# Next key weights' split behind the row copies; output transposes, projection and queries one step on, in the banks of the maxima

## Chip, core and metric

The kernel runs on one core of one Trainium2 chip. The metric is the device time of one execution in microseconds; the median of three runs is 523.71 us (523.55 to 523.9). Inputs and outputs are in the chip's HBM. The core's engines are TensorE (PE), VectorE (DVE), ScalarE (ACT), GpSimd (POOL) and SyncE (SP), which here only issues DMA transfers.

## The reference

A block of a perceiver: cross attention of 256 latents to 4096 context tokens, then causal self attention, then a mixture of experts. Nearly all of the time goes to the cross attention, and only this is touched by the change.

```python
def heads(t):                       # 16 heads of 64
    b, s, _ = t.shape
    return t.reshape(b, s, H, D).transpose(0, 2, 1, 3)
q = heads(x @ Wq)                   # x: 1 x 256 x 256, after a layernorm
k = heads(context @ Wk)             # context: 1 x 4096 x 192
v = heads(context @ Wv)
scores = jnp.einsum('bhid,bhjd->bhij', q, k) * scale
attn = jax.nn.softmax(scores, axis=-1)
out = jnp.einsum('bhij,bhjd->bhid', attn, v)
out = out.transpose(0, 2, 1, 3).reshape(x.shape[0], x.shape[1], INNER)
return out @ Wo + bo                # added to x
```

## The kernel before, in words

**Pairs and steps.** The 16 heads are taken as 8 pairs (PAIRS). A pair has 32 steps (TILES) of 128 context tokens. In a step TensorE makes the scores of 128 tokens against the 256 latents of both heads (scores, lines 1142 and 1143), ScalarE takes the exponential twice out of PSUM, as float32 (probs, line 535) and as float16 (probs_hi, line 540), and GpSimd makes the rest of the split (probs_lo, line 490). TensorE weighs the values with the hi part of two steps back (line 1158) and with the lo part of four steps back (line 1168). There are two score banks, so scores of step t wait until ScalarE is through with step t - 2.

**Turns.** While the last 24 steps of one pair run, the next pair is prepared: queries (lines 1044 to 1053), eight chunks of keys (line 1072), maxima of the scores per latent (max_scores, line 1101, reduced by VectorE at line 717), and eight groups of values (line 1087). Such a stretch and the following eight steps (HEAD) of the new pair are a turn; there are seven, written out one after the other in each engine's queue. Before them stands a beginning in which the first pair is prepared, after them a last stage with steps 8 to 31 of the eighth pair, then self attention and experts.

**Splits.** Operands of the products are float16 in two parts. For the weights of keys and values VectorE makes kv_hi (line 666) and kv_lo (line 668) from kv_raw. For a next pair the key half (columns 0 to 255) is split in step 27, as soon as the last key products are done (K_SPLIT_STEP), the value half in step 6 of the new pair (V_SPLIT_STEP).

**The end of a turn on VectorE.** After step 31: stack_rows copies two rows of negative maxima, which TensorE's max_rows (line 1110) made in the bank max_b[0], into q_both (lines 776 and 777); the values of group 6; take_output reads the weighed sums of the old pair (line 784). Then normalise (lines 790 to 798), values of group 7, take_transposed (line 802), the value weights' split, add_output (line 807). The first scores of the new pair wait for the row copies (q_stacked).

**The outputs.** The normalised outputs of a pair are transposed by TensorE in step 5 of the new pair (transpose_output, line 1178) into kv_b[0], copied by VectorE, and projected in step 6 (project_output, line 1188) into kv_b[1]; VectorE adds them to xs (x_added). In step 8 the queries of the pair after it are made in kv_b[1] (line 1052), which wait for that addition, and VectorE takes them out in split_queries (lines 702 to 710: q_nat twice, then q_pad twice). kv_b[0] and kv_b[1] are the banks in which the chunks of keys and the groups of values are made, max_b[0] and max_b[1] those of the maxima. The transposes, the projection and the queries are in float32.

**SyncE's queue.** Per turn it waits for x_added and loads o_raw, waits for the splits and loads kv_raw, waits for the queries and loads q_raw, then copies the keys into k_st as they are made (restack).

Of the kernel before, what the change touches and what calls it, by code (L numbers as in the profile page):

```python
# [39 lines left out]
P = 128  # L40
N = 256
NQ = N // P
D = 256
# [38 lines left out]
IDENT_CONSTS, ZERO_CONSTS, QK_CONSTS, ALL_CONSTS = 6, 9, 11, 20  # L82
MAX_UNITS = float(np.array([MAX_UNIT] * 2, np.float16).view(np.float32)[0])
STACK_STEPS = (9, 10)
K_SPLIT_STEP, V_SPLIT_STEP = 27, 6
HI_LAG, LO_LAG = 2, 4
DVE_TURN = 3
O_COLS = 2 * HD + 1
# [9 lines left out]
def build(nc, x, ctx_main, ctx_tail, w_kv, w_q, w_o, bo, w_sq, w_sk, w_sv, w_proj, router_w,  # L98
          router_b, w1, w3, w2, out):
    with ExitStack() as stack:  # L100
# [551 lines left out]
        def _(dve):  # L652
# [77 lines left out]
            def prepare(n, t, odd):  # L730
                if t == Q_STEP:
                    split_queries(n)
                maxes = MAX_STEP <= t < MAX_STEP + MAXES // 2
                if maxes:
                    part_max(n, 2 * (t - MAX_STEP))
                if K_STEP <= t < K_STEP + CHUNKS:
                    c = t - K_STEP
                    sl = tokens(CHUNK * c, CHUNK)
                    dve.wait_ge(k_hi_ready, n * CHUNKS + c + 1)
                    dve.wait_ge(restacked[c // 2], n * 96)  # L740
                    dve.scalar_tensor_tensor(k_lo[:, sl], kv_b[c % 2][:, :], 1.0 / W_SCALE, k_hi[:, sl],  # L741
                                             ALU.mult, ALU.subtract).then_inc(k_lo_ready, 1)
                if t in STACK_STEPS:
                    stack_queries(n, odd, STACK_STEPS.index(t))
                if t - 1 in V_STEPS:
                    values(n, V_STEPS.index(t - 1))
                if maxes:
                    part_max(n, 2 * (t - MAX_STEP) + 1)
                if t == M4_STEP:
                    maxima(n)  # L750
                if t == K_SPLIT_STEP and n < PAIRS - 1:
                    split_weights(n + 1, 0, wk_split, n * (CHUNKS + GROUPS) + CHUNKS)

            def values(n, g):

# [43 lines left out]

            def take_transposed(p):  # L800
                dve.wait_ge(o_transposed, p)
                dve.tensor_copy(o_norm_t[:, :], kv_b[0][:, 0:N]).then_inc(o_norm_t_ready, 1)

            def add_output(p):
                dve.wait_ge(wo_ready, p)
                dve.wait_ge(x_added, p)
                dve.tensor_tensor(xs[:, :, :].rearrange("p h d -> p (h d)"), kv_b[1][:, :],
                                  xs[:, :, :].rearrange("p h d -> p (h d)"), ALU.add).then_inc(x_added, 1)

            def finish(p, t):  # L810
                if t == 2:
                    normalise(p)
                if t == 3:
                    values(p, GROUPS - 1)
                if t == 5:
                    take_transposed(p)
                if t == V_SPLIT_STEP and p < PAIRS - 1:
                    split_weights(p + 1, 2 * P, wv_split, (p + 1) * (CHUNKS + GROUPS))
                if t == 7:
                    add_output(p)  # L820

            split_ctx(0)
            split_queries(0, False)
# [21 lines left out]
            def turn(p, odd):  # L845
                for t in range(HEAD, TILES):
                    prepare(p + 1, t, 1 - odd)
                stack_rows(p + 1, 1 - odd)
                values(p + 1, GROUPS - 2)
                take_output(p)  # L850
                for t in range(HEAD):
                    finish(p + 1, t)
# [2 lines left out]
                turn(p, p % 2)  # L855

            for t in range(HEAD, TILES):
                n = (PAIRS - 1) * TILES + t + 1
                if of_dve(t):
                    dve.wait_ge(probs_ready, n)  # L860
                    dve.wait_ge(hi_weighed, n - PROBS)
                    dve.tensor_copy(probs_hi[:, t % PROBS, :], probs[:, t % PROBS, :]).then_inc(hi_dve_ready, 1)
                wait_hi(dve, PAIRS - 1, t, True)
                wait_lo(dve, PAIRS - 1, t - PROBS, True)
                dve.wait_ge(lo_weighed, n - PROBS)
                dve.tensor_tensor(probs_lo[:, t % PROBS, :], probs[:, t % PROBS, :], probs_hi[:, t % PROBS, :],
                                  ALU.subtract).then_inc(lo_dve_ready, 1)
# [152 lines left out]
        def _(pe):  # L1020
# [23 lines left out]
            def queries(n, former=True):  # L1044
                pe.wait_ge(q_loaded, n * 16 + 16)
                if former:
                    pe.wait_ge(x_added, n)
                    wait_values(0, n)
                else:
                    pe.wait_ge(xt_ready, 1)  # L1050
                for c in range(DC):
                    ins = pe.matmul(kv_b[1][:, 0:N], q_raw[:, c, :], xt[:, c, :], start=(c == 0), stop=(c == DC - 1))
                ins.then_inc(q_ready, 1)
# [37 lines left out]
            def max_scores(n, j, former=True):  # L1091

                h, a, c = j % 2, (j // 2) % 2, j // 4
                if a == 0 and h == 0:
                    pe.wait_ge(k_hi_ready, n * CHUNKS + c + 1)
                if j == 0:
                    pe.wait_ge(q_padded, n * 2 + 2)
                banks = max_banks(former)
                if j >= len(banks) or former:
                    pe.wait_ge(max_taken, n * MAXES + j - len(banks) + 1)  # L1100
                pe.matmul(banks[j % len(banks)][:, :], q_pad[:, a, h * P:(h + 1) * P], k_hi[:, tokens(CHUNK * c, CHUNK)],  # L1101
                          start=True, stop=True).then_inc(max_ready, 1)
# [10 lines left out]

            def prepare(n, t, weigh_former):
                maxes = MAX_STEP <= t < MAX_STEP + MAXES // 2
                if t == Q_STEP:
                    queries(n)
                if maxes:
                    max_scores(n, 2 * (t - MAX_STEP))
                if K_STEP <= t < K_STEP + CHUNKS:  # L1120
                    keys(n, t - K_STEP)
                if t in V_STEPS:
                    values(n, V_STEPS.index(t))
                weigh_former()
                if maxes:
                    max_scores(n, 2 * (t - MAX_STEP) + 1)
                if t == ROWS_STEP:
                    max_rows(n)
# [41 lines left out]
                                        start=False, stop=(t == TILES - 1 and h == NQ - 1))  # L1170
                ins.then_inc(lo_weighed, 1)

            def transpose_output(p, last_values):

                pe.wait_ge(o_norm_ready, p)
                wait_values(-1, last_values)
                for h in range(NQ):
                    ins = pe.transpose(kv_b[0][:, h * P:(h + 1) * P], o_norm[:, h, :, :].rearrange("p a n -> p (a n)"),
                                       ident[:, :])
                ins.then_inc(o_transposed, 1)  # L1180

            def project_output(p, last_values):

                pe.wait_ge(o_norm_t_ready, p)
                wait_values(0, last_values)
                pe.wait_ge(o_loaded, p * 16)
                for h in range(NQ):
                    ins = pe.matmul(kv_b[1][:, h * D:(h + 1) * D], o_norm_t[:, h * P:(h + 1) * P], o_raw[:, :],  # L1188
                                    start=True, stop=True)
                ins.then_inc(wo_ready, 1)  # L1190

# [25 lines left out]
            for t in range(HEAD):  # L1217
                scores(0, 0, t, True)
                if t == 1:
                    values(0, GROUPS - 2, False)  # L1220
                if t == 3:
                    values(0, GROUPS - 1, False)
                if t >= HI_LAG:
                    weigh_hi(0, t - HI_LAG, True)
                if t >= LO_LAG:
                    weigh_lo(0, t - LO_LAG)
# [6 lines left out]
            def turn(p, odd):  # L1233
                for t in range(HEAD, TILES):
                    scores(p, odd, t)
                    prepare(p + 1, t, lambda: weigh(p, t))
                scores(p + 1, 1 - odd, 0)
                weigh_hi(p, TILES - 2)
# [2 lines left out]
                for t in range(1, HEAD):  # L1241
# [5 lines left out]
                    if t == 2:  # L1247
                        weigh_lo(p, TILES - 1)
                        values(p + 1, GROUPS - 1)
                    if t == 5:  # L1250
                        transpose_output(p + 1, p + 2)
                    if t == 6:
                        project_output(p + 1, p + 2)
                    if t == 3:
                        weigh_hi(p + 1, 0)
                    if t >= 3:
# [5 lines left out]
                turn(p, p % 2)  # L1262
            for t in range(HEAD, TILES):
                scores(PAIRS - 1, 1, t, last=True)
                weigh(PAIRS - 1, t, True)
            weigh_hi(PAIRS - 1, TILES - 2, last=True)
            weigh_hi(PAIRS - 1, TILES - 1, last=True)
            for t in range(TILES - LO_LAG, TILES):
                weigh_lo(PAIRS - 1, t, True)
            keep_warm(34, max_b[1])  # L1270
            transpose_output(PAIRS, PAIRS)
            keep_warm(12, max_b[1])
            pe.wait_ge(o_norm_t_ready, PAIRS)
            pe.wait_ge(o_loaded, PAIRS * 16)
            for h in range(NQ):
# [8 lines left out]
                ins.then_inc(done, 1)  # L1284


            keep_warm(36, max_b[1])
            for h in range(NQ):
                tile_transposes(bank[h], xn, h, xn_ready, 3 + h, xt_psum)
            keep_warm(10, max_b[1])  # L1290
# [171 lines left out]
```

## Time and profile before

| | |
|---|---|
| median of 3 runs | 523.71 us |
| profiled execution | 523.76 us |
| its span | 521.7 us |
| TensorE busy | 497.4 us (95%) |
| VectorE busy | 409.7 us (79%) |
| ScalarE busy | 384.6 us (74%) |
| GpSimd busy | 310.6 us (60%) |
| granted TensorE clock | 1.0 throughout |

The span runs from the first instruction to the last; the time of the execution has about 2.1 us more around it. Busy times are sums over instructions; a matmul's end is modelled and overlaps the next start, so where TensorE's order is read closely, the distances from start to start count. Idle time of an engine only matters where another one waits for it in the end, which is what the chain of waits and the lanes in order of time show.

### The profile page before, as it was taken

How to read it: one execution, taken by the hardware profiler on the slowest of the kernel's cores; microseconds unless marked ns; L12 is line 12 of the kernel's file. 1: busy time of each engine (PE TensorE's matmuls, PEld its weight loads, DVE VectorE, ACT ScalarE, POOL GpSimd, SP SyncE). 2: the span in 40 equal slices, each digit the busy share in tenths (PEclk: the TensorE clock that was granted, in tenths of full speed). 3: DMA queues.
4: the chain of work that ended last, by engine and by line, in shares of the span. 5: the costliest groups of instructions: out<-in, count | busy, mean ns of one | idle time of the engine just before them, and what ended most of it. 6: DMA issues, size and time to landing. Idle time of an engine off the chain costs nothing.

```text
span 521.7 us, 15267 instructions
## 1 busy us (share of the span) xinstructions
PE 497.4 (95%) x5677; PEld 390.8 (75%) x5678; DVE 409.7 (79%) x741; ACT 384.6 (74%) x730; POOL 310.6 (60%) x279
## 2 busy tenths in 40 slices
PE   4988899999999999999999999999999999989997
PEld 3547568876888688868886888678867888856796
DVE  6994988778877887788778887888688758768774
ACT  3678767887788778977897788778877899427511
POOL 8687746885679567856785679557956780000000
PEclk9999999999999999999999999999999999999999
DMA  8967941315042413241324133312332230000000
GB/s 223 226 145 195 277 110 36 89 43 121 22 92 53 115 26 84 64 103 27 82 75 93 32 76 88 79 44 64 99 68 56 62 73 2 2 1 2 1 1 20
DMA packets 25193, 40.07 MB, mean 77 GB/s; under 512 B 4528, under 2 KB 9392, under 8 KB 25136
## 3 DMA queue, kind: packets, MB, share of 16 engines
q1 hardware_dynamic: 25136, 39.23, 30.9%
q8 instruction: 45, 0.74, 0.6%
q14 instruction: 12, 0.10, 0.1%
HBM read 13.79 MB, written 0.26 MB: 27 GB/s over the span
## 4 chain that ended last, share of the span: by engine, by line
PE 77%; DVE 16%; issue 4%; ACT 2%; DMA 1%; POOL 0%; another core or an unknown queue 0%; DVEq 0%; ACTq 0%
PE bank L1087 12%; PE bank L1072 11%; PE bank L1142 10%; PE bank L1101 9%; PE bank L1158 9%; PE bank L1143 9%; PE bank L1168 5%; DVE max_part L717 4%; PE bank L1374 3%; DVE kv_hi L666 3%; DVE v L757 2%; PE bank L1382 1%; DVE ctx_lo L691 1%; PE bank L1319 1%; PE bank L1188 1%
## 5 line engine op out<-in xcount | busy, mean ns | idle before, releaser
L490 POOL TENSOR_TENSOR probs_lo<-probs,probs_hi 128x512 f16<-128x512 f32 x232 | 269.8, 1176 | 112.6 <-ACT probs_hi L540 108.8
L535 ACT ACTIVATE probs<-bank 128x512 f32<-128x512 f32 x256 | 155.2, 606 | 51.7 <-PE bank L1143 40.4
L717 DVE TENSOR_REDUCE max_part<-bank 128x1 f32<-128x512 f32 x256 | 165.8, 684 | 17.0 <-PE bank L1101 17.0
L540 ACT ACTIVATE probs_hi<-bank 128x512 f16<-128x512 f32 x248 | 149.8, 604 | 0.0
L1142 PE MATMUL bank<-q_both,k_st 128*128 128x256 f16 x512 | 125.8, 273 | 5.3 <-DVE q_both L777 3.2
L1143 PE MATMUL bank<-q_both,k_st 128*128 128x256 f16 x512 | 125.6, 273 | 0.0
L1158 PE MATMUL bank<-v,probs_hi 128*128 128x129 f16 x1024 | 99.2, 220 | 0.4 <-ACT probs_hi L540 0.3
L1101 PE MATMUL bank<-k_hi,q_pad 128*128 128x512 f16 x256 | 93.9, 378 | 2.5 <-DVE max_part L717 2.2
L1158 PEld LDWEIGHTS bank<-v,probs_hi 128*128 128x128 f16 x1024 | 76.9, 98 | 22.8 <-ACT probs_hi L540 0.5
L1168 PE MATMUL bank<-v,probs_lo 128*128 128x65 f16 x1024 | 70.9, 193 | 0.0
L1143 PEld LDWEIGHTS bank<-q_both,k_st 128*128 128x128 f16 x512 | 49.9, 98 | 16.2
L757 DVE SCALAR_TENSOR_TENSOR v<-bank,v 128x512 f16<-128x512 f32 x58 | 39.6, 682 | 27.7 <-ACT v L565 27.7
L1142 PEld LDWEIGHTS bank<-q_both,k_st 128*128 128x128 f16 x512 | 49.6, 97 | 13.2 <-ACT probs_hi L540 5.8
L1087 PE MATMUL bank<-kv_hi,ctx_st 128*128 128x128 f16 x256 | 56.1, 219 | 0.0
L1087 PE MATMUL bank<-kv_lo,ctx_st 128*128 128x128 f16 x256 | 56.1, 219 | 0.0
L1087 PE MATMUL bank<-kv_lo,ctx_hi 128*128 128x128 f16 x256 | 56.0, 219 | 0.0
L1087 PE MATMUL bank<-kv_hi,ctx_lo 128*128 128x128 f16 x256 | 56.0, 219 | 0.0
L1087 PE MATMUL bank<-kv_hi,ctx_hi 128*128 128x128 f16 x256 | 56.0, 219 | 0.0
L741 DVE SCALAR_TENSOR_TENSOR k_lo<-bank,k_hi 128x512 f16<-128x512 f32 x56 | 38.7, 692 | 21.2 <-ACT k_hi L554 21.1
L1168 PEld LDWEIGHTS bank<-v,probs_lo 128*128 128x128 f16 x1024 | 53.8, 97 | 0.2
L565 ACT ACTIVATE v<-bank 128x512 f16<-128x512 f32 x64 | 38.7, 605 | 14.4 <-PE bank L1087 14.3
L554 ACT ACTIVATE k_hi<-bank 128x512 f16<-128x512 f32 x64 | 38.3, 598 | 13.9 <-PE bank L1072 9.1
(183 smaller groups left out, 771.8 us busy)
## 6 DMA issues: line engine op xcount, KB each, us to landing
k_st<-k_hi SPq DMA_DIRECT2D x128, 128.0 KB, 2.3
k_st<-k_lo SPq DMA_DIRECT2D x64, 128.0 KB, 2.3
kv_raw<-in_w_kv SPq DMA_DIRECT2D x9, 256.0 KB, 2.9
w_sb<-in_w SPq DMA_DIRECT2D x1, 1280.0 KB, 12.7
q_raw<-in_w_q SPq DMA_DIRECT2D x9, 128.0 KB, 2.5
probs<-in_ctx_main SPq DMA_DIRECT2D x2, 512.0 KB, 6.3
probs<-in_ctx_tail SPq DMA_DIRECT2D x4, 256.0 KB, 7.5
v<-in_ctx_main SPq DMA_DIRECT2D x2, 512.0 KB, 11.3
```

The source lines that it names most:

```text
L490: pool.tensor_tensor(probs_lo[:, t % PROBS, :], probs[:, t % PROBS, :], probs_hi[:, t % PROBS, :], ALU.subtract).then_inc(lo_ready, 1)
L535: act.activation(probs[:, t % PROBS, :], score_b[t % 2][:, :], ACT.Exp).then_inc(probs_ready, 1)
L540: act.activation(probs_hi[:, t % PROBS, :], score_b[t % 2][:, :], ACT.Exp).then_inc(hi_ready, 1)
L717: dve.tensor_reduce(max_part[:, j % 4, j // 4:j // 4 + 1], banks[j % len(banks)][:, :], AX_X, ALU.max).then_inc(max_taken, 1)
L757: dve.scalar_tensor_tensor(v_part(g, 0), kv_group(g), 1.0 / W_SCALE, v_part(g, HD), ALU.mult, ALU.subtract).then_inc(v_lo_ready, 1)
L1072: ins = pe.matmul(kv_b[c % 2][:, :], w[:, at:at + P], data[:, tokens(CHUNK * c, CHUNK)], start=(s == 0), stop=(s == 4))
L1087: ins = pe.matmul(kv_b[g % 2][:, j * P:(j + 1) * P], data[:, tokens(P * (GROUP * g + j), P)], w[:, at:at + P], start=(s == 0), stop=(s == 4))
L1101: pe.matmul(banks[j % len(banks)][:, :], q_pad[:, a, h * P:(h + 1) * P], k_hi[:, tokens(CHUNK * c, CHUNK)], start=True, stop=True).then_in ...
L1142: pe.matmul(o, k_st[:, one, sl], q_stack(odd)[:, one, :], start=True, stop=False)
L1143: ins = pe.matmul(o, k_st[:, two, sl], q_stack(odd)[:, two, :], start=False, stop=True)
L1158: ins = pe.matmul(out_b[a][:, h * O_COLS:(h + 1) * O_COLS], probs_hi[:, t % PROBS, at:at + P], v[:, t, a, 0:O_COLS], start=(t == 0 and h = ...
L1168: ins = pe.matmul(out_b[a][:, h * O_COLS + HD:(h + 1) * O_COLS], probs_lo[:, t % PROBS, at:at + P], v[:, t, a, HD:O_COLS], start=False, st ...
```

## The change

It does four things. The key weights' split for the pair after the next leaves step 27 and goes behind the two row copies at the end of the 24 steps, ahead of group 6's values. The output transposes go from step 5 to step 6 and into max_b[1]. The projection goes from step 6 of a pair to its step 8 and into max_b[0]; its addition to xs goes from the end of step 7 on VectorE to step 8, behind split_queries (for the last one to step 10 of the last stage). The queries go from step 8 to step 7, the ones of the first turn too. Waits follow: the queries no longer wait for x_added, the first maxima do; transposes and projection no longer wait for values taken.

```diff
-K_SPLIT_STEP, V_SPLIT_STEP = 27, 6
+V_SPLIT_STEP = 6
+T_STEP, NEXT_Q_STEP, O_STEP = 6, 7, 8
@@ VectorE, prepare
                 if t == Q_STEP:
                     split_queries(n)
+                if t == O_STEP and n > 1:
+                    add_output(n - 1)
...
-                if t == K_SPLIT_STEP and n < PAIRS - 1:
-                    split_weights(n + 1, 0, wk_split, n * (CHUNKS + GROUPS) + CHUNKS)
@@ VectorE, take_transposed and add_output
-                dve.tensor_copy(o_norm_t[:, :], kv_b[0][:, 0:N]).then_inc(o_norm_t_ready, 1)
+                dve.tensor_copy(o_norm_t[:, :], max_b[1][:, 0:N]).then_inc(o_norm_t_ready, 1)
...
-                dve.tensor_tensor(xs[:, :, :].rearrange("p h d -> p (h d)"), kv_b[1][:, :],
+                dve.tensor_tensor(xs[:, :, :].rearrange("p h d -> p (h d)"), max_b[0][:, :],
@@ VectorE, finish
-                if t == 5:
+                if t == T_STEP:
                     take_transposed(p)
                 if t == V_SPLIT_STEP and p < PAIRS - 1:
                     split_weights(p + 1, 2 * P, wv_split, (p + 1) * (CHUNKS + GROUPS))
-                if t == 7:
-                    add_output(p)
@@ VectorE, turn
                 stack_rows(p + 1, 1 - odd)
+                if p + 2 < PAIRS:
+                    split_weights(p + 2, 0, wk_split, (p + 1) * (CHUNKS + GROUPS) + CHUNKS)
                 values(p + 1, GROUPS - 2)
@@ VectorE, last stage
             for t in range(HEAD, TILES):
+                if t == O_STEP + 2:
+                    add_output(PAIRS - 1)
@@ TensorE, queries, max_scores, prepare
                 if former:
-                    pe.wait_ge(x_added, n)
                     wait_values(0, n)
...
                 if j == 0:
                     pe.wait_ge(q_padded, n * 2 + 2)
+                    if former:
+                        pe.wait_ge(x_added, n)
...
-                if t == Q_STEP:
-                    queries(n)
@@ TensorE, transpose_output and project_output (their values waits go, the banks change)
-                wait_values(-1, last_values)
...
-                    ins = pe.transpose(kv_b[0][:, h * P:(h + 1) * P], o_norm[:, h, :, :].rearrange("p a n -> p (a n)"),
+                    ins = pe.transpose(max_b[1][:, h * P:(h + 1) * P], o_norm[:, h, :, :].rearrange("p a n -> p (a n)"),
...
-                wait_values(0, last_values)
...
-                    ins = pe.matmul(kv_b[1][:, h * D:(h + 1) * D], o_norm_t[:, h * P:(h + 1) * P], o_raw[:, :],
+                    ins = pe.matmul(max_b[0][:, h * D:(h + 1) * D], o_norm_t[:, h * P:(h + 1) * P], o_raw[:, :],
@@ TensorE, the first eight steps, turn, last stage
+                if t == NEXT_Q_STEP:
+                    queries(1)
...
                     scores(p, odd, t)
+                    if t == O_STEP and p > 0:
+                        project_output(p)
...
-                    if t == 5:
-                        transpose_output(p + 1, p + 2)
-                    if t == 6:
-                        project_output(p + 1, p + 2)
+                    if t == T_STEP:
+                        transpose_output(p + 1)
+                    if t == NEXT_Q_STEP and p + 2 < PAIRS:
+                        queries(p + 2)
...
                 scores(PAIRS - 1, 1, t, last=True)
+                if t == O_STEP:
+                    project_output(PAIRS - 1)
```

The small products that only keep TensorE busy after the last stage change from max_b[1] to max_b[0], as the last transposes now use max_b[1].

## Rows read from the trace of the kernel before

**Rows 1.** The page's chain that ended last; the list of waits: us, times, longest.
```profile
PE 77%; DVE 16%; issue 4%; ACT 2%; DMA 1%; POOL 0%; another core or an unknown queue 0%; DVEq 0%; ACTq 0%
...
PE bank L1142 <- DVE q_both L777: 3.2, 6, 0.5
...
PE bank L1072 <- DVE q_nat L704: 1.1, 1, 1.1
```

**Rows 2.** TensorE in order of time: start us, us, instruction, idle before, releaser.
```profile
150.51 0.28 PE L1110 MATMUL bank<-ident_h,neg_max 128*1 128x128 f16 x4
...
152.19 0.28 PE L1168 MATMUL bank<-v,probs_lo 128*128 128x65 f16 x4
153.00 0.27 PE L1142 MATMUL bank<-q_both,k_st 128*128 128x256 f16 x1 [0.53 <-DVE q_both L777]
...
156.24 0.28 PE L1168 MATMUL bank<-v,probs_lo 128*128 128x65 f16 x4
```

**Rows 3.** VectorE in order of time, same stretch.
```profile
148.80 1.26 DVE L666 TENSOR_SCALAR kv_hi<-kv_raw 128x256 f16<-128x256 f32 x1
150.09 1.26 DVE L668 SCALAR_TENSOR_TENSOR kv_lo<-kv_raw,kv_hi 128x256 f16<-128x256 f32 x1
151.28 0.68 DVE L757 SCALAR_TENSOR_TENSOR v<-bank,v 128x512 f16<-128x512 f32 x1
...
152.44 0.41 DVE L777 CAST q_both<-bank 1x256 f16<-1x256 f32 x1
155.73 0.69 DVE L757 SCALAR_TENSOR_TENSOR v<-bank,v 128x512 f16<-128x512 f32 x1 [2.88 <-ACT v L565]
```

**Rows 4.** ScalarE in order of time, same stretch.
```profile
149.50 0.63 ACT L565 ACTIVATE v<-bank 128x512 f16<-128x512 f32 x1
...
151.86 0.59 ACT L540 ACTIVATE probs_hi<-bank 128x512 f16<-128x512 f32 x1
```

**Rows 5.** The seventh turn, all engines in order of time.
```profile
416.45 0.59 ACT L540 ACTIVATE probs_hi<-bank 128x512 f16<-128x512 f32 x1
...
416.77 0.28 PE L1168 MATMUL bank<-v,probs_lo 128*128 128x65 f16 x4
417.10 0.28 PE L1142 MATMUL bank<-q_both,k_st 128*128 128x256 f16 x1
...
423.45 0.28 PE L1142 MATMUL bank<-q_both,k_st 128*128 128x256 f16 x1
```

**Rows 6.** GpSimd in order of time around the split of the key weights.
```profile
147.53 3.55 POOL L490 TENSOR_TENSOR probs_lo<-probs,probs_hi 128x512 f16<-128x512 f32 x3 [1.21 <-ACT probs_hi L540]
151.43 4.68 POOL L490 TENSOR_TENSOR probs_lo<-probs,probs_hi 128x512 f16<-128x512 f32 x4 [0.36 <-ACT probs_hi L540]
```

**Rows 7.** TensorE in order of time, steps 5 to 9 of the pair.
```profile
159.34 0.28 PE L1142 MATMUL bank<-q_both,k_st 128*128 128x256 f16 x1
...
159.78 0.38 PE L1178 MATMUL bank<-ident,o_norm 128*128 128x128 f32 x2
160.00 0.39 PE L1158 MATMUL bank<-v,probs_hi 128*128 128x129 f16 x4
...
160.35 0.27 PE L1142 MATMUL bank<-q_both,k_st 128*128 128x256 f16 x1
...
163.23 1.03 PE L1052 MATMUL bank<-xt,q_raw 128*128 128x256 f32 x4
...
164.44 0.27 PE L1142 MATMUL bank<-q_both,k_st 128*128 128x256 f16 x1
```

**Rows 8.** ScalarE in order of time, hi parts of steps 4 and 5.
```profile
159.64 0.62 ACT L540 ACTIVATE probs_hi<-bank 128x512 f16<-128x512 f32 x1
...
160.60 0.65 ACT L540 ACTIVATE probs_hi<-bank 128x512 f16<-128x512 f32 x1
```

**Rows 9.** VectorE in order of time, from the queries to the first key chunk.
```profile
164.29 0.42 DVE L702 TENSOR_SCALAR q_nat<-bank 128x256 f16<-128x256 f32 x1 [1.57 <-PE bank L1052]
...
166.94 0.69 DVE L741 SCALAR_TENSOR_TENSOR k_lo<-bank,k_hi 128x512 f16<-128x512 f32 x1 [0.35 <-ACT k_hi L554]
```

More of the change, by code:

```diff
@@ L1171, in weigh_lo, with transpose_output, project_output @@
                 ins.then_inc(lo_weighed, 1)
-            def transpose_output(p, last_values):
+            def transpose_output(p):
                 pe.wait_ge(o_norm_ready, p)
-                wait_values(-1, last_values)
                 for h in range(NQ):
-                    ins = pe.transpose(kv_b[0][:, h * P:(h + 1) * P], o_norm[:, h, :, :].rearrange("p a n -> p (a n)"),
+                    ins = pe.transpose(max_b[1][:, h * P:(h + 1) * P], o_norm[:, h, :, :].rearrange("p a n -> p (a n)"),
                                        ident[:, :])
                 ins.then_inc(o_transposed, 1)
-            def project_output(p, last_values):
+            def project_output(p):
                 pe.wait_ge(o_norm_t_ready, p)
-                wait_values(0, last_values)
                 pe.wait_ge(o_loaded, p * 16)
                 for h in range(NQ):
-                    ins = pe.matmul(kv_b[1][:, h * D:(h + 1) * D], o_norm_t[:, h * P:(h + 1) * P], o_raw[:, :],
+                    ins = pe.matmul(max_b[0][:, h * D:(h + 1) * D], o_norm_t[:, h * P:(h + 1) * P], o_raw[:, :],
                                     start=True, stop=True)
@@ L1269, in _ @@
                 weigh_lo(PAIRS - 1, t, True)
-            keep_warm(34, max_b[1])
-            transpose_output(PAIRS, PAIRS)
-            keep_warm(12, max_b[1])
+            keep_warm(34, max_b[0])
+            transpose_output(PAIRS)
+            keep_warm(12, max_b[0])
             pe.wait_ge(o_norm_t_ready, PAIRS)
@@ L1284, in tile_transposes @@
                 ins.then_inc(done, 1)
-            keep_warm(36, max_b[1])
+            keep_warm(36, max_b[0])
             for h in range(NQ):
```

## The prediction

> **What bounds the kernel now.** I read the chain of work that ended last first. Three quarters of it are TensorE and a sixth is VectorE [rows 1], so TensorE in its written order sets the time, and VectorE enters where TensorE must wait for it. The list of waits says where: the first scores of a new pair wait for the copies of the rows into q_both, six times, half a microsecond each [rows 1]. Six of the seven turns from one head pair to the next have this wait, and the lanes repeat from turn to turn, so one turn read closely stands for all. I take the turn whose pair begins at 153.00 us, and read TensorE, VectorE, ScalarE and GpSimd over the same stretch, adding up start to start, because the engine pipelines its matmuls and the ends shown overlap the next start.
>
> TensorE's lane shows the last group of lo products at 152.19 and the next scores at 153.00, 0.81 us later, where a hi and a lo group together take 0.35 elsewhere (160.00 to 160.35) [rows 2, 7]. So over half a microsecond is lost. VectorE's lane gives the reason. It runs kv_hi and kv_lo of the next key weights from 148.80 for 2.5 us, then the values of group 5, then the two row copies, whose second ends at 152.85 [rows 3]. All that these later ones need was there long before: ScalarE's half of group 5 ended at 149.50 + 0.63 = 150.13 [rows 4], and the products that make the rows start at 150.51 [rows 2].
>
> **The key weights' split behind the copies.** What is removed: 1.26 + 1.26 us of VectorE ahead of the copies [rows 3]. Group 5 then starts at about 150.17 and ends near 150.8, the rows are in PSUM by then (150.51 + 0.28), and two copies of the 0.41 shown, 0.45 apart, end near 151.8, well before TensorE is through with the step before. What is late next: the first scores also wait until ScalarE has emptied the bank two steps back, an exponential from 151.86 to 152.45 [rows 4]. With 0.06 us from such an end to the start that it releases (417.04 to 417.10, next paragraph), they start at 152.51. Gain 0.49 us.
>
> This can be seen without the change: the seventh turn has no following pair and so no split. There the same lo group at 416.77 is followed by scores at 417.10, 0.33 us later where the other turns take 0.81, and ScalarE's exponential ended at 416.45 + 0.59 = 417.04, just before [rows 5]. 0.81 less 0.33 is 0.48. So I take 0.48 us for each of six turns, 2.88 us. The following steps shift as a whole: from these scores to the sixth scores of the pair are 6.34 us with the split (153.00 to 159.34) and 6.35 in the seventh turn (417.10 to 423.45) [rows 2, 5, 7].
>
> Where the split goes: behind it stand group 6's values, which now wait 2.88 us for ScalarE until 155.73 [rows 3]. The split now runs from 151.8 to 154.3 and group 6 is asked for at 155.24. The cover is 0.9 us; if the split took longer than that, the read-out of the outputs behind it would be late. No one needs the split weights before the next turn's first key products, 10 us on.
>
> GpSimd works back to back there, and its lo part of step 31 must be there when TensorE asks for it, now at 156.24 [rows 2], after the change at 155.75. A run of three with the split inside takes 3.55 us, 1.18 each; a run of four without it 4.68, 1.17 each [rows 6]. The split costs GpSimd nothing to speak of, and the third of the four ends at 154.9: 0.8 us to spare.
>
> By the Trainium skill ("SBUF — State Buffer", section "SBUF: two separate sides") VectorE and GpSimd share a port pair as an exclusive lock, and whichever starts first holds it for its whole instruction. That would allow a GpSimd that stands still for both split instructions; the trace agrees on VectorE's side only.
>
> **Output transposes, projection and queries in other steps.** Nothing is added or removed on TensorE: two fp32 transposes (0.22 us, 159.78 to 160.00), the projection and the queries (0.86 us each: 164.44 less 163.23 is 1.21, of which the two weighing groups are 0.35) [rows 7]. What changes is which short steps hold them. A step with scores 0.44 and weighing 0.35 alone is 0.79 us of TensorE, while ScalarE needs 0.96 (two exponentials, 159.64 to 160.60 from hi to hi) [rows 8]. So an empty step makes TensorE wait, and a step with extra work is covered. Before, the extras are in steps 5 (transposes), 6 (projection), 8 (queries); after, in 6, 7 and 8. Step 5 becomes empty. In the old clock: scores 5 at 159.34, plus 0.79 is 160.13, but scores 6 need the hi part of step 4, 159.64 + 0.62 = 160.26, plus 0.06: 160.32. The transposes so far filled this hole nearly wholly (scores 6 at 160.35) [rows 7]. Then step 6 is 1.01 us: scores 7 at 161.33; they need the hi part of step 5 at 160.60 + 0.65 = 161.25, plus 0.06, which is just met [rows 8]. Step 7 with the queries is 1.65: scores 8 at 162.98. Step 8 with the projection is 1.65: scores 9 at 164.63. Today they are at 164.44 [rows 7]. That costs 0.19 us in each of the same six turns, 1.14 us.
>
> In the seventh turn there are no queries to move. Steps 6 and 8 pay a hole of about 0.18, today steps 9 and 10 do: the last stage there goes at ScalarE's pace anyway. I take zero, with 0.2 either way. Before the first turn the queries go one step up too and fill a hole (0.2 us), but there TensorE later waits 1.1 us for VectorE's q_nat, which comes out of a chain that the change doesn't touch [rows 1]: zero again.
>
> **VectorE after the move.** With the gain of 0.49 taken off, scores 6 start at 159.83 (160.32 in the old clock), the transposes run from 160.27, and the copy to o_norm_t starts near 160.7. With 0.42 for it, as for the row copies, and 1.26 for both instructions of the value weights' split, that ends at 163.6. The queries are ready by 162.3 (scores 7 at 160.84, plus 0.44, 0.86 and some 0.2), so the idle 1.57 us before q_nat goes [rows 9]. From q_nat to the end of q_pad are 2.30 us (166.94 - 0.35 - 164.29), the addition of the output now stands behind them (0.68 us, as the other reads of a whole bank, e.g. group 6's 0.69 [rows 3]): 166.6. The first k_lo is due at 166.94 less the shift of 0.30, 166.64 [rows 9]. Even so it is just in time. On SyncE's queue the load of o_raw waits for this addition, some 3 us later than now, and behind it stand the kv_raw and q_raw loads and the restacking of the keys, which waits for the second k_lo two steps on; nobody needs those weights before the end of the turn. The wait that moves from the queries to the first maxima stands about 2 us before that product's turn. The banks of the maxima are idle in these steps, so other banks cost nothing.
>
> **Sum.** -2.88 + 1.14 = -1.74 us. The profiled execution took 523.76 us (span 521.7 and 2.1 around it), 0.05 above the median: 522.0 us for either, 0.33% less.
>
> **The rivals.** (1) The hole in step 5 costs nothing: ScalarE is earlier there than reckoned. Without the loss it is 523.7 - 2.9 = 520.8. For it: ScalarE's times in a run of short steps vary by 0.05 (0.62 and 0.65) [rows 8]. Against: that is a quarter of the hole. Chance 0.12. (2) The wait only changes its place: the split, now right before group 6 and the read-out, runs past 155.2 because GpSimd is busy without a break, and the first weighing of the new pair waits for the read-out. From 0.9 us over its 2.5 on, each 0.1 us costs 0.6 us in all; with 0.2 us of it, or with a second hole in the short steps, it is 523.2. For it: the kv_hi and kv_lo of 1.26 each are already slowed by GpSimd. Against: they have the same neighbour today. Chance 0.20. (3) Slower: VectorE gets into the turn late. The addition stands behind q_pad now, and in the key steps VectorE has little air. If k_lo 0 comes more than 1.2 us late (its 0.35 of idle time, and what the second k_lo and the first maximum have after it), TensorE waits as in the first turn, where it lost 1.1 us at q_nat [rows 1]: six times 1.1 is 6.6, giving 528.6. My late reckoning has it just in time, so 0.04. (4) Slower too: GpSimd stands still for both split instructions, 2.5 us less 0.8 to spare, 1.7 us in six turns, about 532; the run of three in [rows 6] speaks against it: 0.02. This one is what the Trainium skill's lock would do at its hardest.
>
> **How the numbers follow.** Forecast 0.62, rivals 0.12, 0.20, 0.04 and 0.02. The range takes in the forecast, the first rival's 520.8 and the second's 523.2, with 0.2 for the unsettled ends: 520.6 to 523.4. A measurement of this kernel can tell 0.2%, 1.05 us, from none, so faster means below 522.66: forecast, first rival and a fifth of the second, 0.78. The rest of the second is no difference, 0.16. Slower 0.06.
>
> **What would show it.** In the changed profile the wait of the first scores for q_both is gone and one for ScalarE's exponential of 0.2 us stands there, in all seven turns; kv_hi and kv_lo lie between the row copies and group 6; scores 6 come 0.98 us after scores 5; the turns are 0.3 us shorter each. It is wrong if scores 0 still start 0.8 us after the last lo group, if a wait for the read-out or for a maximum appears, or if the turns keep their length.

## The result and the profile after

The changed kernel takes 522.39 us in the median (521.49 to 523.95), the kernel before 523.97 beside it; the ratio is 0.9963 with a 95% interval of 0.9951 to 0.9976. A second comparison (e12 below) gave 0.9975 (0.9963 to 0.9987). The two intervals overlap from 1.3 to 1.9 us of gain. Forecast were 522.0 us and a gain of 1.74. Two executions stand far from all others and count in no ratio: one of e3 at 847.16 us, with a granted clock of 0.557, and one of the kernel before, in the comparison of e1 to e4, at 2866.81 us.

The page of the changed kernel, sections 1 and 4. The chain of waits has lost nearly half of its VectorE share, against [rows 1].

```profile
PE 499.5 (96%) x5677; PEld 390.9 (75%) x5678; DVE 411.2 (79%) x741; ACT 383.5 (74%) x730; POOL 312.9 (60%) x279
...
PE 86%; DVE 9%; ACT 2%; issue 2%; DMA 1%; POOL 0%; another core or an unknown queue 0%; DVEq 0%; ACTq 0%
```

TensorE of the changed kernel in order of time, the turn that answers to the one read before: start, length, instruction.

```profile
152.21 0.28 PE L1170 MATMUL bank<-v,probs_lo 128*128 128x65 f16 x4
152.53 0.28 PE L1144 MATMUL bank<-q_both,k_st 128*128 128x256 f16 x1
...
158.88 0.28 PE L1144 MATMUL bank<-q_both,k_st 128*128 128x256 f16 x1
...
159.86 0.28 PE L1144 MATMUL bank<-q_both,k_st 128*128 128x256 f16 x1
...
160.34 0.44 PE L1179 MATMUL bank<-ident,o_norm 128*128 128x128 f32 x2
160.62 0.39 PE L1160 MATMUL bank<-v,probs_hi 128*128 128x129 f16 x4
...
160.97 0.27 PE L1144 MATMUL bank<-q_both,k_st 128*128 128x256 f16 x1
...
164.27 0.27 PE L1144 MATMUL bank<-q_both,k_st 128*128 128x256 f16 x1
```

The first scores now come 0.32 us after the last lo group, as in the seventh turn of before [rows 5]; 0.81 it was [rows 2]. The hole ahead of scores 6 is there: 0.98 us from scores 5 (158.88) to scores 6 (159.86). The wait for VectorE's q_both, 3.2 us in all before [rows 1], is gone from the list of waits. A third thing was not foreseen: the transposes are followed by the next group after 0.28 us instead of 0.22 [rows 7], and start at 160.34, where the scores' 0.44 would have let them go at 160.30. Their row is 0.44 us long here, as in e1 and e3 below, where they wait for o_norm; it is 0.38 in the same turn before [rows 7] and in the changed kernel's seventh turn, where they don't. Step 6 takes 1.11 us, not 1.01.

VectorE of the changed kernel in the same stretch.

```profile
151.36 0.41 DVE L778 CAST q_both<-bank 1x256 f16<-1x256 f32 x1
151.71 0.27 DVE L667 TENSOR_SCALAR kv_hi<-kv_raw 128x256 f16<-128x256 f32 x1
152.01 1.27 DVE L669 SCALAR_TENSOR_TENSOR kv_lo<-kv_raw,kv_hi 128x256 f16<-128x256 f32 x1
155.27 0.69 DVE L758 SCALAR_TENSOR_TENSOR v<-bank,v 128x512 f16<-128x512 f32 x1 [2.00 <-ACT v L566]
...
157.95 2.33 DVE L797 TENSOR_TENSOR o_norm<-o_both,inv_sum 128x128 f32<-128x128 f32 x2
...
165.00 0.69 DVE L808 TENSOR_TENSOR xs<-bank,xs 128x512 f32<-128x512 f32 x1
166.77 0.69 DVE L744 SCALAR_TENSOR_TENSOR k_lo<-bank,k_hi 128x512 f16<-128x512 f32 x1 [1.08 <-ACT k_hi L555]
```

The split begins where forecast, takes 1.57 us instead of the 2.5 reckoned, since kv_hi is no longer held up, and ends with 2 us of air. But the two o_norm products, 1.33 us together in the kernel before, take 2.33 us here and end at 160.28, just when step 6 asks for them. GpSimd's lane tells the rest; the first row is this turn, the others the seventh, which has no split.

```profile
151.45 14.54 POOL L491 TENSOR_TENSOR probs_lo<-probs,probs_hi 128x512 f16<-128x512 f32 x12 [0.41 <-ACT probs_hi L541]
...
415.07 4.50 POOL L491 TENSOR_TENSOR probs_lo<-probs,probs_hi 128x512 f16<-128x512 f32 x4 [0.41 <-ACT probs_hi L541]
420.01 8.29 POOL L491 TENSOR_TENSOR probs_lo<-probs,probs_hi 128x512 f16<-128x512 f32 x7 [0.44 <-ACT probs_hi L541]
```

Without a split GpSimd pauses 0.44 us after four instructions, and VectorE's o_norm in that turn takes 1.34. With it, GpSimd's lane shows no pause for twelve instructions (gaps under 0.15 us do not show in it).

**Where the time went.** The max_rows products, one group in each turn, mark the turns. Two of them in the kernel before (that of [rows 2] at 150.51 and this), then in the changed one:

```profile
203.41 0.28 PE L1110 MATMUL bank<-ident_h,neg_max 128*1 128x128 f16 x4
```

```profile
97.82 0.28 PE L1114 MATMUL bank<-ident_h,neg_max 128*1 128x128 f16 x4
...
150.53 0.28 PE L1114 MATMUL bank<-ident_h,neg_max 128*1 128x128 f16 x4
...
203.25 0.28 PE L1114 MATMUL bank<-ident_h,neg_max 128*1 128x128 f16 x4
```

A turn is 52.90 us before and 52.71 or 52.72 after: 0.19 in each of six. The stretch from the first scores of all to the first turn's rows is 52.05 before and 51.82 after, and the one from the seventh turn's rows to the last transposes 37.89 and 37.80. So the change brings 6 x 0.19 + 0.23 + 0.09 = 1.5 us in the traces, in the range of both comparisons. (The profiled execution itself took 522.68 us, 1.1 less; its first scores came at 46.00 instead of 45.56, which nothing in the change touches.)

### The profile page after: what moved, and what is told of

It reads as the page before. It is cut to its first block, busy times and chain, and to the rows that moved or that the text cites. A ratio compares the mean times of both kernels' runs of the same rounds, so it can differ in the third digit from the quotient of the medians.

```text
span 520.6 us, 15252 instructions
## 1 busy us (share of the span) xinstructions
PE 499.5 (96%) x5677; PEld 390.9 (75%) x5678; DVE 411.2 (79%) x741; ACT 383.5 (74%) x730; POOL 312.9 (60%) x279
## 4 chain that ended last, share of the span: by engine, by line
PE 86%; DVE 9%; ACT 2%; issue 2%; DMA 1%; POOL 0%; another core or an unknown queue 0%; DVEq 0%; ACTq 0%
PE bank L1089 13%; PE bank L1074 12%; PE bank L1144 12%; PE bank L1160 11%; PE bank L1145 10%; PE bank L1105 10%; PE bank L1170 6%; PE bank L1380 3%; DVE max_part L718 2%; PE bank L1388 1%; PE bank L1054 1%; PE bank L1325 1%; PE bank L1188 1%; DVE kv_hi L667 1%; PE bank L1036 1%
```

## The experiments

All comparisons are with the kernel before on the same chip. I give the turn (start of one max_rows to the next) beside the time: 52.90 before, 52.71 changed. Within a trace most of the six turns agree to 0.02 us, and all to 0.08. The beginning varies more from execution to execution, and it is in the times: the first scores of all come at 45.56 us in the profile before, at 48.66 in that of e1, at 47.18 in e2's and at 48.74 in e6's, where the page has a granted clock of 8 tenths instead of 9 in the first three of its 40 slices. Where time and turns differ, the turns say what an edit does.

**e1: the split alone.** The first question was what each half does.

```diff
 # kernel before
-                if t == K_SPLIT_STEP and n < PAIRS - 1:
-                    split_weights(n + 1, 0, wk_split, n * (CHUNKS + GROUPS) + CHUNKS)
...
                 stack_rows(p + 1, 1 - odd)
+                if p + 2 < PAIRS:
+                    split_weights(p + 2, 0, wk_split, (p + 1) * (CHUNKS + GROUPS) + CHUNKS)
```

> The kernel before with one part of the change: the key weights' split behind the row copies; transposes, projection and queries stay in steps 5, 6 and 8. Theory of the prediction (the split's cover is free, the hole in the short steps is the only loss of the change): 0.49 us gained in each of six turns and nothing lost, 2.9 us less than before, about 520.8. Rival, read from the changed profile (with the split in its new place GpSimd has no pause, and VectorE's two o_norm products take 2.33 us instead of 1.33, ending 160.28 in the turn at 153): the transposes of step 5, due at 159.3, wait about 1.0 us; the turns get 0.5 us longer than before, about 527.

Measured: 528.57 us, ratio 1.0085 (1.0068 to 1.0102), turn 53.49: six times 0.59, or 3.5 us, by the turns. The half from which all of the gain was forecast makes the kernel slower by itself. The transposes in the lane of TensorE, and the rows in the list of waits:

```profile
163.97 0.44 PE L1178 MATMUL bank<-ident,o_norm 128*128 128x128 f32 x2 [0.85 <-DVE o_norm L794]
```

```profile
PEld bank L1178 <- DVE o_norm L794: 6.9, 7, 1.1
...
PE bank L1178 <- DVE o_norm L794: 5.1, 6, 0.8
```

The first scores do come 0.49 us earlier (0.32 us after the last lo group), but the transposes of step 5 start 1.0 us late. The prediction's theory is refuted, and what happens is the rival.

**e2: the moves alone.** The changed kernel with the split back in step 27.

```diff
 # changed kernel
-                if p + 2 < PAIRS:
-                    split_weights(p + 2, 0, wk_split, (p + 1) * (CHUNKS + GROUPS) + CHUNKS)
...
+                if t == K_SPLIT_STEP and n < PAIRS - 1:
+                    split_weights(n + 1, 0, wk_split, n * (CHUNKS + GROUPS) + CHUNKS)
```

> The kernel before with the other part of the change: transposes, projection and queries in steps 6, 7 and 8 and in the other banks; the key weights' split stays in step 27. Theory of the prediction: 0.19 us more in each of six turns, 1.1 us more than before, about 524.9, with two holes of 0.18 us in front of scores 5 and scores 6, and the 0.5 us wait for q_both as before. Rival (the moves bring something by themselves): at or below the time before.

Measured: 525.24 us, ratio 1.0029 (1.0013 to 1.0046), turn 53.10, 0.19 or 0.20 above before. That is the hole in step 5, as worked out: scores 6 come 0.98 us after scores 5 here too. So each half alone costs, and together they gain.

**e3: the transposes back in step 5.** The changed kernel with one constant changed.

```diff
-T_STEP, NEXT_Q_STEP, O_STEP = 6, 7, 8
+T_STEP, NEXT_Q_STEP, O_STEP = 5, 7, 8
```

> The changed kernel with the output transposes in step 5 instead of 6, queries and projection still in 7 and 8. Theory of the prediction (the transposes fill the hole of 0.18 us in front of scores 6 and their operand is ready): 1.1 us less than the changed kernel. Rival (o_norm is late by GpSimd, ending 160.28): the transposes wait about 1.0 us in step 5, and scores 7 come 0.8 us later than in the changed kernel: 4.7 us more than it.

Measured: 527.51 us (the median of three, 526.99 to 530.23), ratio 1.0091 (1.006 to 1.0122), turn 53.50, which is 0.79 above the changed kernel's. Six times that is 4.7 us, as the rival said.

```profile
161.07 0.44 PE L1179 MATMUL bank<-ident,o_norm 128*128 128x128 f32 x2 [0.85 <-DVE o_norm L797]
```

The move to step 6 is thus no loss of 0.19 us but what keeps a wait of 1.0 us off TensorE.

**e5: one instruction for o_norm.** Why is o_norm late? It is two instructions of 128 columns; e5 makes them one, with e3's steps (T_STEP 5).

```diff
-                for a in range(2):
-                    ins = dve.tensor_tensor(o_norm[:, :, a, :], o_both[:, a, :, :],
-                                            inv_sum[:, a, :, :].broadcast_to([P, NQ, HD]), ALU.mult)
-                ins.then_inc(o_norm_ready, 1)
+                dve.tensor_tensor(o_norm[:, :, :, :].rearrange("p h a n -> p a h n"), o_both[:, :, :, :],
+                                  inv_sum[:, :, :, :].broadcast_to([P, 2, NQ, HD]), ALU.mult).then_inc(o_norm_ready, 1)
```

> The changed kernel with the transposes in step 5, as the run e3, but the two o_norm products (2.33 us there, each held up by GpSimd) made as one instruction of 256 columns. Theory (each VectorE instruction with both operands in SBUF waits for the GpSimd instruction that runs, so halving their number halves the delay): o_norm takes 1.3 us, is there when step 5 asks, the transposes fill the hole and the time is 1.7 us under the changed kernel, some 6.5 under e3. Rival (the time goes with the columns, not with the instructions): 2.3 us again and the time of e3.

Measured: 521.51 us, ratio 0.9954 (0.9934 to 0.9974), turn 52.59: 0.12 under the changed kernel and 0.91 under e3. VectorE, same columns in total:

```profile
157.36 1.26 DVE L796 TENSOR_TENSOR o_norm<-o_both,inv_sum 128x256 f32<-128x256 f32 x1
```

1.26 us for 256 columns in one instruction, 2.33 for 2 x 128: the time goes with the number of instructions that meet GpSimd, not with the columns. Of the 1.7 us expected under the changed kernel 0.7 came by the turns. The rest is a new hole: with the transposes in 5, step 6 is the empty one, and scores 7 wait 0.15 us (e10 takes that up).

**e6: the split cut to 8 columns.** The weights of the next pairs are not split beyond 8 columns, so this kernel leaves that work out.

```diff
 # e3
-                    split_weights(p + 2, 0, wk_split, (p + 1) * (CHUNKS + GROUPS) + CHUNKS)
+                    split_weights(p + 2, 0, wk_split, (p + 1) * (CHUNKS + GROUPS) + CHUNKS, 8)
```

> The changed kernel with the transposes in step 5, as e3, and the key weights' split of each turn cut to 8 of its 256 columns (the rest of the weights is left as it was, so the outputs mean nothing). Theory (the split in its new place, beside a GpSimd that has no pause, pushes GpSimd's instructions so that both o_norm products meet one): o_norm takes 1.33 us as in the seventh turn, which has no split, and the time is 1.7 us under the changed kernel. Rival (the earlier first scores alone shift GpSimd): 2.33 us and the time of e3.

Measured: 521.84 us, ratio 0.9961 (0.9941 to 0.998), turn 52.59. VectorE, then GpSimd:

```profile
154.33 0.92 DVE L667 TENSOR_SCALAR kv_hi<-kv_raw 128x8 f16<-128x8 f32 x1
155.28 1.08 DVE L669 SCALAR_TENSOR_TENSOR kv_lo<-kv_raw,kv_hi 128x8 f16<-128x8 f32 x1
...
160.50 1.33 DVE L797 TENSOR_TENSOR o_norm<-o_both,inv_sum 128x128 f32<-128x128 f32 x2
```

```profile
154.07 4.50 POOL L491 TENSOR_TENSOR probs_lo<-probs,probs_hi 128x512 f16<-128x512 f32 x4 [0.41 <-ACT probs_hi L541]
159.02 10.87 POOL L491 TENSOR_TENSOR probs_lo<-probs,probs_hi 128x512 f16<-128x512 f32 x9 [0.44 <-ACT probs_hi L541]
```

The first scores are as early as in the changed kernel, but GpSimd has its pause of 0.44 us again and o_norm takes 1.33. So it is the split, by what it costs GpSimd, that makes o_norm late, and not the earlier scores. VectorE's own instructions on 8 columns take 0.92 and 1.08 us: nearly all of that is waiting for the GpSimd instruction that runs (the first of these ends at 155.23, kv_hi at 155.25).

**e9: the split alone, with one o_norm instruction.** e1 with e5's edit.

> The run e1 (only the key weights' split moved; transposes in 5, projection in 6, queries in 8) with o_norm as one instruction. Theory (the wait for o_norm is all that spoils the split's move): the transposes are in time in step 5, the turns keep the full 0.49 us, 2.9 us under the kernel before, about 520.8, without any of the moves. Rival (the moves are needed for something else too, such as the wait of the queries for the addition): over 522.

Measured: 521.21 us, ratio 0.9939 (0.9926 to 0.9952), turn 52.43. That is 0.47 under before, the prediction's 0.48 without its 0.19, and 1.06 under e1. No output step had to be moved for it.

**e10: and the queries in step 6.** Steps 5, 6, 8 for transposes, queries and projection, o_norm as one instruction.

```diff
 # e5
-T_STEP, NEXT_Q_STEP, O_STEP = 5, 7, 8
+T_STEP, NEXT_Q_STEP, O_STEP = 5, 6, 8
```

> e5 (transposes 5, queries 7, projection 8, o_norm as one instruction) with the queries in step 6. Theory: e5's hole of 0.15 us in front of scores 7 comes from its empty step 6; with the queries in 6 the empty step 7 has a ScalarE that is ahead, and the hole goes: 0.9 us under e5, about 520.6. Rival (the hole goes to scores 8): the time of e5.

Measured: 520.59 us, ratio 0.9939 (0.9925 to 0.9952), turn 52.43 or 52.44, 0.15 under e5. TensorE in the short steps:

```profile
158.15 0.28 PE L1142 MATMUL bank<-q_both,k_st 128*128 128x256 f16 x1
...
159.18 0.27 PE L1142 MATMUL bank<-q_both,k_st 128*128 128x256 f16 x1
...
160.83 0.27 PE L1142 MATMUL bank<-q_both,k_st 128*128 128x256 f16 x1
...
161.62 0.27 PE L1142 MATMUL bank<-q_both,k_st 128*128 128x256 f16 x1
...
163.27 0.27 PE L1142 MATMUL bank<-q_both,k_st 128*128 128x256 f16 x1
```

Step 7, empty now, takes 0.79 us (160.83 to 161.62) with no wait, since the 0.86 us of queries ahead let ScalarE get ahead. This and e9 are 3 us under the kernel before, and under the changed kernel too, whose ratio in the same comparison was 0.9975 (0.9963 to 0.9987); between the two the medians (520.59 and 521.21) decide little, as their ratios are the same.

**e4, e7, e8, e11: the queries in step 4.** These fall back, and show the limit. e4 puts the queries in step 4 and into max_b[0], the projection into kv_b[1].

```diff
 # changed kernel
-T_STEP, NEXT_Q_STEP, O_STEP = 6, 7, 8
+T_STEP, NEXT_Q_STEP, O_STEP = 6, 4, 8
@@ keys(n, 1)
+                    if former:
+                        pe.wait_ge(x_added, n)
```

> The changed kernel with the queries in step 4 (0.86 us of TensorE in the first of the short steps) and in the first maxima bank, the projection in step 8 in the second bank of keys and values; the wait for x_added goes to the second chunk of keys. Theory (a short step without extra work leaves TensorE waiting for ScalarE, and any extra work ahead covers it): both holes of 0.18 us and the 0.10 us at the transposes go, 0.45 us in each of six turns, 2.7 us less than the changed kernel, about 519.7. Rival (holes only move to steps 7 and 8): the time of the changed kernel.

Measured: 525.67 us, ratio 1.0041 (1.0026 to 1.0056), turn 53.35. The holes before scores 5 and 6 went, one of 0.19 us came in step 7, which is empty now (the rival had that), and a wait of 0.85 us came where the edit had put x_added:

```profile
PE bank L1076 <- DVE xs L809: 4.1, 6, 0.7
```

e7 takes that wait away again: projection in step 7 into max_b[1], x_added asked for at the second maximum.

```diff
 # e4
+                    if t == O_STEP:            # O_STEP = 7
+                        project_output(p + 1)
...
+                if j == 1 and former:          # max_scores, instead of keys(n, 1)
+                    pe.wait_ge(x_added, n)
```

> The changed kernel with queries in step 4 (bank max_b[0]), transposes in 6, projection in 7 (both in max_b[1]), the addition as before in step 8 and the wait for it at the second maximum instead of at the second chunk of keys, where e4 lost 0.85 us in a turn. Theory: without that wait, the holes and the wait for o_norm go but for 0.06 us, 0.39 in each of six turns, 2.3 us under the changed kernel. Rival (VectorE, which gets into the key steps later, makes TensorE wait at another place): not under the changed kernel.

Measured: 527.7 us, ratio 1.0074 (1.0046 to 1.0102), turn 53.70. Of the short steps only 0.06 us of hole are left, but TensorE now waits 1.37 us for the first maximum. TensorE, then VectorE ahead of it:

```profile
171.90 0.39 PE L1105 MATMUL bank<-k_hi,q_pad 128*128 128x512 f16 x1 [1.20 <-DVE max_part L719]
```

```profile
161.75 1.29 DVE L667 TENSOR_SCALAR kv_hi<-kv_raw 128x256 f16<-128x256 f32 x1
...
168.09 1.14 DVE L769 COPY q_both<-q_nat 64x512 f16<-64x512 f16 x1
...
169.98 1.01 DVE L771 COPY q_both<-q_nat 64x256 f16<-64x256 f16 x1
```

Three short VectorE instructions (about 0.3, 0.29 and 0.22 us in the changed kernel) met a GpSimd instruction each and took 1.0 us or so: 0.99 + 0.85 + 0.79 = 2.6 us more. VectorE's first maximum starts at 171.16 where the changed kernel has 169.59, 1.37 us later when counted from the rows' products (150.73 and 150.53); the rest of the 2.6 fell into idle time of VectorE, 1.08 and 0.50 us at the first two k_lo of the changed kernel. This is the third rival of the prediction, VectorE late in the key steps, in another kernel. What share of the 2.6 us comes from the moved queries and what from the moved projection was not tried apart.

> e7 with o_norm as one instruction, as in e5. Theory: TensorE doesn't wait for o_norm in e7 any more, so the 1.0 us that VectorE gains are slack: the time of e7 within 0.5 us. Rival: VectorE's backlog at the first keys counts, and 1 us a turn less of it gives up to some us.

e8 (e7 with one o_norm instruction): 527.33 us, ratio 1.0059 (1.0037 to 1.0081), turn 53.70, as e7: VectorE only waits longer for the transposes.

> e8 with the four copies of the queries into q_both (stack_queries) in steps 19 and 21 instead of 9 and 10. Theory (VectorE is late in the first key steps by its backlog, to which these copies add up to 2.6 us while GpSimd is busy): the wait of 1.37 us for max_part goes in six turns, 8.2 us under e8, about 519.1. Rival (VectorE has no air in the key steps, so the wait only comes later, or the copies make it where they now are): less than half of that.

e11 (STACK_STEPS = (19, 21) in e8): 527.66 us, ratio 1.0069 (1.0056 to 1.0082), turn 53.74. The theory falls: the wait at the first maximum is gone, and TensorE waits 0.83 and 0.59 us for maxima behind the two new places of the copies. VectorE has no air for them there either.

**e12: the changed kernel again.**

> The changed kernel itself beside these three, on the same chip: 1.9 us under the kernel before by the first comparison; by the profile's turns (52.90 to 52.71 us) 1.2 us under it.

Measured: 522.33 us, ratio 0.9975 (0.9963 to 0.9987), turn 52.71.

## Why the prediction held, and where it didn't

**The first scores (0.48 us in six turns).** Right in place and size: 0.81 us became 0.32, and what is late next is ScalarE's exponential, as the seventh turn had shown. e9's turn, 0.47 under before, is this term alone.

**The hole in the short steps (0.19).** Right: 0.98 us between scores 5 and 6, and e2's turn is 0.19 longer.

**What failed: "The split costs GpSimd nothing to speak of".** In its old place the split costs GpSimd little indeed: three subtractions took 3.55 us with it [rows 6], and 3.50 in the changed kernel, at 147.55, without it. (The comparison with 1.17 us each in a run of four was not a clean one: the fourth of them had to wait for its hi part, which ScalarE made from 154.21 to 154.80, and the lane merges such small gaps. The seventh turn's 4.50 us for four is the pace.) The prediction carried this small cost over to the new place. There, in the changed kernel, four subtractions take 0.57 us more than 4.50, and the first two have it all. The start of that run again, for four instructions, and then the first and the second alone:

```profile
151.45 5.07 POOL L491 TENSOR_TENSOR probs_lo<-probs,probs_hi 128x512 f16<-128x512 f32 x4 [0.41 <-ACT probs_hi L541]
```

```profile
151.45 1.54 POOL L491 TENSOR_TENSOR probs_lo<-probs,probs_hi 128x512 f16<-128x512 f32 x1 [0.41 <-ACT probs_hi L541]
152.96 1.34 POOL L491 TENSOR_TENSOR probs_lo<-probs,probs_hi 128x512 f16<-128x512 f32 x1
```

The fourth thus ends at 156.52, when its next hi part is already there, and the pause of 0.44 us is gone. ScalarE of the changed kernel:

```profile
155.65 0.59 ACT L541 ACTIVATE probs_hi<-bank 128x512 f16<-128x512 f32 x1
```

Behind this end, 156.24, GpSimd starts at 156.49. In the kernel before it starts 0.16 us behind the end of the same hi part (156.11 + 0.59 = 156.70, start 156.86 in the first row below), which would be 156.40 here. It is late by 0.09 us, and by these rows that decides what happens to the second o_norm product. GpSimd's next three subtractions and that product, in the kernel before and then in the changed one:

```profile
156.86 2.46 POOL L490 TENSOR_TENSOR probs_lo<-probs,probs_hi 128x512 f16<-128x512 f32 x2 [0.74 <-ACT probs_hi L540]
159.38 0.28 DVE L796 TENSOR_TENSOR o_norm<-o_both,inv_sum 128x128 f32<-128x128 f32 x1
159.44 1.24 POOL L490 TENSOR_TENSOR probs_lo<-probs,probs_hi 128x512 f16<-128x512 f32 x1
```

```profile
156.49 2.45 POOL L491 TENSOR_TENSOR probs_lo<-probs,probs_hi 128x512 f16<-128x512 f32 x2
158.98 1.15 POOL L491 TENSOR_TENSOR probs_lo<-probs,probs_hi 128x512 f16<-128x512 f32 x1
159.01 1.27 DVE L797 TENSOR_TENSOR o_norm<-o_both,inv_sum 128x128 f32<-128x128 f32 x1
```

Before, the product starts 0.06 us ahead of GpSimd, which is waiting for a hi part, and takes 0.28; after, it starts 0.03 behind it and takes 1.27. The first product meets a running GpSimd instruction in both kernels. So o_norm takes 2.33 us, where the prediction's working of VectorE, which doesn't mention it, left it at 1.33. In the changed kernel this costs 0.10 us of six turns, 0.6 us in all (step 6 of 1.11 us for 1.01). The turn gained 0.19 where 0.30 was forecast.

The Trainium skill ("SBUF — State Buffer", section "SBUF: two separate sides") says that of a GpSimd instruction and a VectorE one that needs the shared ports, the one that starts first holds them for its whole instruction. I took it up only at its hardest, as a fourth rival; by e5, e6 and the closed pause the trace agrees with it on both sides, in small portions: 0.57 us for GpSimd, and up to one GpSimd instruction for each of VectorE's. Which one started first can't be read from the starts of the rows alone: kv_hi at 151.71 begins 0.26 us behind GpSimd's row at 151.45 and yet takes only 0.27, and it is GpSimd's that gets longer.

**What it hid.** The prediction called the moved transposes a pure cost. By e1 and e3 they are what makes the change a gain at all: in step 5 they would wait 1.0 us. That the sum came out near the mark is luck in this point: the change had both halves, and the one hid what the other broke. Asked for the split alone, the same working would have said 520.8 for what is 528.6.

**VectorE's late reckoning.** The prediction had the addition to xs end at 166.6 and the first k_lo due at 166.64, just in time. It ended at 165.69, and k_lo, at 166.77, waited for ScalarE with 1.08 us of air. The reckoning had booked 1.26 us for each of the two instructions of the value weights' split; the kernel before takes 0.28 and 1.26 for them:

```profile
160.54 0.28 DVE L666 TENSOR_SCALAR kv_hi<-kv_raw 128x256 f16<-128x256 f32 x1
```

**Ends of the kernel.** Beginning and last stage were taken as zero; they gave 0.23 and 0.09 us. The beginning's part comes with the moves (e2 has it too, 51.84), not with the split (e1, 52.02). How the queries' earlier step gets past VectorE's chain there was not tried apart.

**The range and the rivals.** 522.39 lies in 520.6 to 523.4. The sum of the forecast was -2.88 + 1.14 = -1.74; by the traces it is -2.88 + 1.14 + 0.6 - 0.3 = -1.4, near the 1.5 counted from the stretches. Of the signs named, the scores, the split and scores 6 came as said; the turns are 0.2 us shorter, not 0.3. Rival 1 (no hole) did not happen, nor did rival 2 (the split ends 2 us before group 6) or rival 4 (0.57 us of GpSimd, not 2.5); rival 3 did not here, but it is what stopped e7.

## What to carry to other kernels

When an instruction is moved on one engine, look at what it does to the engine that shares its ports, and then at the next instruction that needs a pause of that engine: the cost can come 6 us later, at instructions that nobody touched, and less than 0.1 us can decide it. A cost read in the old place, 0.05 us here, says little of the new one, 0.57. Where short instructions must pass beside such a neighbour, fewer and longer ones are cheaper: one of 256 columns took 1.26 us, two of 128 took 2.33, or 1.33 where the second one just found a gap. And of two edits made together, work out each alone as well, since the one that looks like a cost can be the one that covers the other.

## What the runs showed of the hardware that was not expected

Fewer columns did not make an instruction shorter beside GpSimd. On 8 columns kv_hi and kv_lo took 0.92 and 1.08 us (e6), on 256 they took 0.27 and 1.27 (changed kernel). Both kv_hi began 0.26 us after the start of a GpSimd subtraction. The one on 8 columns waited for its end, and the subtraction took its usual 1.16 us; the one on 256 went through, and the subtraction took 1.54. In e7 kv_hi on 256 columns began 0.03 us after GpSimd's start at 161.72 and took 1.29. So a GpSimd instruction was under way each time, and which engine was held up differed; what decides it, no run here shows.
